# Native sparse attention on eight cores: probabilities scaled by diagonal products, and half of the transposed tiles copied by VectorE

### What is the reference?

```python
csim = where(cmask, einsum('bhgid,bhjd->bhgij', qg, ck) * scale, NEG)
c_out = einsum('bhgij,bhjd->bhgid', softmax(csim), cv)       # 127 compressed keys
imp = softmax(concat([-1000, csim[..., 1:].mean(axis=2)]))[..., 1:]
sel_val, sel_idx = top_k(imp, 4)                             # four blocks of 16 keys
fsim = where(fmask, einsum(fq, fk) * scale, NEG)             # selected blocks + own
f_out = einsum(softmax(fsim), fv)
ssim = where(smask, einsum(sqw, skc) * scale, NEG)           # window of 64
s_out = einsum(softmax(ssim), svc)
out = gates[..., 0:1]*c_out + gates[..., 1:2]*f_out + gates[..., 2:3]*s_out
```

### What was edited?

VectorE no longer multiplies the probabilities. ScalarE's exponentials write bf16 P, Pw (window) and Pc (compressed) directly; VectorE makes three 128x128 diagonal matrices of gate/sum per head, and TensorE multiplies each P tile with the diagonal, which transposes and scales in one product; the window part is added by a second product into the same PSUM tile (two more products per head). The transposed tiles are now f32 in PSUM, so a batch holds 4 tiles instead of 8; even batches are copied by ScalarE, odd ones by VectorE, into six buffers instead of three. The mean of the compressed scores over four heads comes from products accumulated in PSUM instead of a VectorE reduction. TensorE's window scores move behind the products with V, and those are interleaved with the transposes two batches apart. VectorE's copies of head h-1 stand at the end of its round for head h.

```diff
@@ -581,11 +586,15 @@
         t.matmul(self.psS[:, sl:sl + 512], self.idb[:, :],
                  self.cmask[:, tau * 128:(tau + 1) * 128].unsqueeze(1)
                  .to_broadcast([128, G, 128]), start=True, stop=False)
+        t.matmul(self.psS[:, sl + 512:sl + 640], self.idb[:, :],
+                 self.cmask[:, tau * 128:(tau + 1) * 128], start=True, stop=False)
         for g in range(G):
-            mm = t.matmul(self.psS[:, sl + g * 128:sl + (g + 1) * 128],
-                          self.qb[kvh % 2][:, g * TOK + tau * 128:
-                                           g * TOK + (tau + 1) * 128],
-                          self.ckT[:, kvh * 128:(kvh + 1) * 128],
+            q = self.qb[kvh % 2][:, g * TOK + tau * 128:g * TOK + (tau + 1) * 128]
+            ck = self.ckT[:, kvh * 128:(kvh + 1) * 128]
+            t.matmul(self.psS[:, sl + g * 128:sl + (g + 1) * 128], q, ck,
+                     start=False, stop=(g == G - 1))
+            mm = t.matmul(self.psS[:, sl + 512:sl + 640], q, ck,
                           start=False, stop=(g == G - 1))
         mm.then_inc(self.s_sc, 1)
...
     def pe_ptr(self, t, h, b):
+        u, g = divmod(h, 4)
         n = self.tb0[h] + b
+        nt = self.n_tiles(h)
+        dg, P = self.dg[h % 2], self.P[h % 2]
         if b == 0:
             t.wait_ge(self.s_p, h + 1)
         if n >= 2:
-            t.wait_ge(self.s_te, n - 1)
-        bank = self.bk[4 + n % 2][:, :].bitcast(BF16)
-        for k in range(8 * b, min(8 * b + 8, self.n_tiles(h))):
-            ins = t.transpose(bank[:, (k % 8) * 128:(k % 8 + 1) * 128],
-                              self.P[h % 2][:, k * 128:(k + 1) * 128],
-                              self.idb[:, :])
+            t.wait_ge(self.s_te[n % 2], n // 2)
+        for k in range(4 * b, min(4 * b + 4, nt)):
+            out = self.bk[4 + n % 2][:, (k % 4) * 128:(k % 4 + 1) * 128]
+            if k == 0:
+                ins = t.matmul(out, self.Pc[u % 2][:, g * 128:(g + 1) * 128],
+                               dg[0][:, :], start=True, stop=True)
+                continue
+            ins = t.matmul(out, P[:, (k - 1) * 128:k * 128], dg[1][:, :],
+                           start=True, stop=(k < nt - 2))
+            if k >= nt - 2:
+                o = g * 256 + (k - nt + 2) * 128
+                ins = t.matmul(out, self.Pw[u % 2][:, o:o + 128], dg[2][:, :],
+                               start=False, stop=True)
         ins.then_inc(self.s_tb, 1)
...
@@ -740,23 +763,17 @@
                 self.pe_comp(t, u + 1)
             if h + 1 < NH:
                 self.pe_fine(t, h + 1)
+            nb = self.n_batch(h - 1) if h >= 1 else 0
+            for b in range(min(2, nb)):
+                self.pe_ptr(t, h - 1, b)
+            if fill[1]:
+                self.pe_q(t, qg, fill[0], fill[1])
+            for b in range(nb):
+                self.pe_pv(t, h - 1, b)
+                if b + 2 < nb:
+                    self.pe_ptr(t, h - 1, b + 2)
             if g == 3 and u + 1 < NU:
                 self.pe_window(t, u + 1)
-            if h >= 1:
-                nb = self.n_batch(h - 1)
-                self.pe_ptr(t, h - 1, 0)
-                if nb > 1:
-                    self.pe_ptr(t, h - 1, 1)
-            if fill[1]:
-                self.pe_q(t, qg, fill[0], fill[1])
-            if h >= 1:
-                self.pe_pv(t, h - 1, 0)
-                if nb > 2:
-                    self.pe_ptr(t, h - 1, 2)
-                if nb > 1:
-                    self.pe_pv(t, h - 1, 1)
-                if nb > 2:
-                    self.pe_pv(t, h - 1, 2)
...
@@ -813,7 +831,9 @@
         k = h % 2
         c = 0 if tau < 4 else 1
         s.wait_ge(self.s_tt, h + 1)
-        s.activation(self.S[k][:, 0:KT], self.S[k][:, 0:KT], ACT.Exp, scale=-1.0,
+        if h >= 2:
+            s.wait_ge(self.s_tb, self.tb0[h - 1])
+        s.activation(self.P[k][:, 0:KT], self.S[k][:, 0:KT], ACT.Exp, scale=-1.0,
                      bias=self.fmin[k][:, c:c + 1],
                      accum_out=self.sums[par][:, 3 * g + 1:3 * g + 2]
                      ).then_inc(self.s_ex, 1)
...
@@ -821,9 +841,12 @@
     def act_window(self, s, u):
         par = u % 2
         s.wait_ge(self.s_wm, u + 1)
+        if u >= 2:
+            s.wait_ge(self.s_tb, self.tb0[4 * (u - 1)])
         for g in range(G):
-            w = self.Ssl[:, g * 256:(g + 1) * 256]
-            s.activation(w, w, ACT.Exp, scale=-1.0, bias=self.wmin[:, g:g + 1],
+            c = slice(g * 256, (g + 1) * 256)
+            s.activation(self.Pw[par][:, c], self.Ssl[:, c], ACT.Exp, scale=-1.0,
+                         bias=self.wmin[:, g:g + 1],
                          accum_out=self.sums[par][:, 3 * g + 2:3 * g + 3]
                          ).then_inc(self.s_we, 1)
...
@@ -841,13 +864,14 @@
     def act_ptr(self, s, h):
         for b in range(self.n_batch(h)):
             n = self.tb0[h] + b
-            nk = min(8, self.n_tiles(h) - 8 * b)
+            if n % 2 == 1:
+                continue
+            nk = min(4, self.n_tiles(h) - 4 * b)
             s.wait_ge(self.s_tb, n + 1)
-            if n >= 3:
-                s.wait_ge(self.s_pv, n - 2)
-            s.copy(self.PT[n % 3][:, 0:nk * 128],
-                   self.bk[4 + n % 2][:, :].bitcast(BF16)[:, 0:nk * 128]
-                   ).then_inc(self.s_te, 1)
+            if n >= 6:
+                s.wait_ge(self.s_pv, n - 5)
+            s.copy(self.PT[n % 6][:, 0:nk * 128], self.bk[4][:, 0:nk * 128]
+                   ).then_inc(self.s_te[0], 1)
...
@@ -941,20 +965,15 @@
         if u >= 1:
             v.wait_ge(self.s_ce, u)
         for g in range(G):
-            ins = v.tensor_scalar(
+            v.tensor_scalar(
                 self.cs[:, g * 128:(g + 1) * 128],
                 self.psS[:, sl + g * 128:sl + (g + 1) * 128], -SCALE, BIG,
                 op0=ALU.mult, op1=ALU.min, accum_out=self.cmin[:, g:g + 1])
-        ins.then_inc(self.s_sl, 1)
-        v.drain()
-        v.tensor_reduce(
-            self.imp[:, 0:127],
-            self.cs[:, :].rearrange("p (g b) -> p b g", g=G)[:, 0:127, :],
-            axis=AX, op=ALU.add)
-        v.drain()
-        v.tensor_reduce(self.r1[:, 0:1], self.imp[:, :], axis=AX, op=ALU.min)
-        v.drain()
-        v.tensor_scalar(self.r1[:, 0:1], self.r1[:, 0:1], 0.25, None, op0=ALU.mult)
+        v.tensor_scalar(
+            self.imp[:, 0:127], self.psS[:, sl + 512:sl + 639], -0.25 * SCALE, 1000.0,
+            op0=ALU.mult, op1=ALU.min, accum_out=self.r1[:, 0:1]
+            ).then_inc(self.s_sl, 1)
         v.drain().then_inc(self.s_ca, 1)
...
@@ -1017,35 +1036,34 @@
         ins.then_inc(self.s_sl, 1)
         v.drain().then_inc(self.s_wm, 1)
-    def dve_scale(self, v, h):
+    def dve_diag(self, v, h):
         u, g = divmod(h, 4)
         kvh, tau = divmod(u, NT)
-        k = h % 2
-        par = u % 2
-        P, S = self.P[k], self.S[k]
-        last = 256 * tau
         v.wait_ge(self.s_ex, h + 1)
         v.wait_ge(self.s_we, h + 1)
-        w = self.Ssl[:, g * 256:(g + 1) * 256]
         if h >= 2:
             v.wait_ge(self.s_tb, self.tb0[h - 1])
-        v.reciprocal(self.rec[:, :], self.sums[par][:, 3 * g:3 * g + 3])
+        v.reciprocal(self.rec[:, :], self.sums[u % 2][:, 3 * g:3 * g + 3])
         v.drain()
         o = tau * 96 + (kvh * G + g) * 3
-        v.tensor_tensor(self.prd[:, :], self.rec[:, :], self.gates[:, o:o + 3],
-                        op=ALU.mult)
-        v.drain()
-        v.tensor_scalar(w, w, self.prd[:, 2:3], None, op0=ALU.mult)
-        if tau >= 1:
-            v.tensor_scalar(P[:, 128:128 + last], S[:, 0:last], self.prd[:, 1:2], None,
-                            op0=ALU.mult)
-        v.tensor_scalar(P[:, 0:128], self.Pc[par][:, g * 128:(g + 1) * 128],
-                        self.prd[:, 0:1], None, op0=ALU.mult)
-        v.drain()
-        v.scalar_tensor_tensor(P[:, 128 + last:384 + last], S[:, last:last + 256],
-                               self.prd[:, 1:2], w,
-                               op0=ALU.mult, op1=ALU.add)
+        for b in range(3):
+            v.tensor_scalar(self.dg[h % 2][b][:, :], self.idb[:, :],
+                            self.rec[:, b:b + 1], self.gates[:, o + b:o + b + 1],
+                            op0=ALU.mult, op1=ALU.mult)
         v.drain().then_inc(self.s_p, 1)
+    def dve_ptr(self, v, h):
+        for b in range(self.n_batch(h)):
+            n = self.tb0[h] + b
+            if n % 2 == 0:
+                continue
+            nk = min(4, self.n_tiles(h) - 4 * b)
+            v.wait_ge(self.s_tb, n + 1)
+            if n >= 6:
+                v.wait_ge(self.s_pv, n - 5)
+            v.tensor_copy(self.PT[n % 6][:, 0:nk * 128], self.bk[5][:, 0:nk * 128]
+                          ).then_inc(self.s_te[1], 1)
...
@@ -1091,7 +1109,7 @@
             if h < NH:
                 self.dve_fine(v, h)
             if h >= 1:
-                self.dve_scale(v, h - 1)
```

(31 more changed lines are left out.)

### Where does the old version spend its time?

The page is one execution under the profiler, slowest core; times in us unless marked ns, Lnnn a source line. Parts: engine busy times, 40 slices in busy tenths (PEclk is TensorE's granted clock), DMA queues, the critical chain, the costliest instruction groups (busy, mean ns, idle before and its releaser), DMA issues.

```text
span 5758.7 us, 75060 instructions; the slowest of 8 cores (5706.7 to 5758.7 us)
## 1 busy us (share of the span) xinstructions
PE 4757.1 (83%) x25288; PEld 2268.8 (39%) x25288; DVE 2804.5 (49%) x6079; ACT 1683.1 (29%) x3219; POOL 147.6 (3%) x281
## 2 busy tenths in 40 slices
PE   4999996767767767656999999999964999699995
PEld 1444443433434434433444444444422444233332
DVE  0104317777777877874223144443264655444442
ACT  0110014555555555553001111111132111333333
POOL 0000000000000000000000000000000000000000
PEclk8999997888888888868999999999986999899997
DMA  9343441111111011113768677778478578535456
GB/s 153 57 70 71 86 70 28 28 28 28 34 20 35 19 36 28 28 57 79 152 148 212 133 179 179 179 177 97 87 206 192 120 158 179 142 77 112 92 119 197
DMA packets 184501, 589.25 MB, mean 102 GB/s; under 512 B 50880, under 2 KB 69952, under 8 KB 143040
## 3 DMA queue, kind: packets, MB, share of 16 engines
q0 software_dynamic: 39888, 272.68, 28.3%
q1 hardware_dynamic: 143088, 309.67, 18.0%
q10 hardware_dynamic: 1152, 2.10, 0.1%
HBM read 759.53 MB, written 97.52 MB: 149 GB/s over the span
## 4 chain that ended last, share of the span: by engine, by line
PE 58%; DVE 14%; DMA 10%; DVEq 9%; issue 5%; ACT 2%; another core or an unknown queue 1%; SPq 0%; ACTq 0%; POOL 0%; POOLq 0%
PE ps L1543 18%; PE ps L1610 10%; PE ps L499 8%; PE ps L1641 5%; PE ps L534 4%; DMA vbias<-b 3%; PE ps L567 3%; DMA res<-y 3%; DVEq L1001 2%; DVE sS L1002 2%; DVEq L1044 2%; PE ps L1587 2%; DVE sP L1045 2%; DMA bmc<-bm_scr 1%; DMA y_out<-yb 1%
## 5 line engine op out<-in xcount | busy, mean ns | idle before, releaser
L1543 PE MATMUL ps<-wr,xT 128*128 128x512 bf16 x6144 | 1408.5, 386 | 33.1 <-DMA wr<-w 21.5
L1543 PEld LDWEIGHTS ps<-wr,xT 128*128 128x128 bf16 x6144 | 606.3, 99 | 754.4 <-issue 83.7
L1610 PE MATMUL ps<-pfm,wr 128*128 128x512 bf16 x2752 | 596.5, 379 | 0.8 <-ACT pfm L1775 0.8
L567 PE MATMUL ps<-xall,fr 128*128 128x512 bf16 x2048 | 525.5, 412 | 0.0
L499 PE MATMUL ps<-xall,fr 128*128 128x512 bf16 x2048 | 465.1, 389 | 72.4 <-DMA xall<-xt 37.2
L848 ACT COPY pT<-ps 128x1024 bf16<-128x1024 bf16 (+2 forms) x448 | 327.2, 767 | 460.3 <-PE ps L645 459.4
L1610 PEld LDWEIGHTS ps<-pfm,wr 128*128 128x128 bf16 x2752 | 268.4, 98 | 322.1 <-issue 1.3
L645 PE MATMUL ps<-idb,sP 128*128 128x128 bf16 x2560 | 230.7, 246 | 170.6 <-DVEq L1048 170.5
L1953 DVE SCALAR_TENSOR_TENSOR act<-ps,b1s,sg 128x512 bf16<-128x512 f32 x172 | 128.9, 750 | 448.0 <-PE ps L1610 339.1
L1842 DVE TENSOR_TENSOR wr<-wr,ps 128x512 bf16<-128x512 bf16 x256 | 175.3, 685 | 351.8 <-PE ps L1498 349.2
L816 ACT ACTIVATE sS<-sS,fmin 128x256 f32<-128x256 f32 (+7 forms) x256 | 321.1, 1254 | 82.9 <-DVEq L1006 81.5
(11 more groups left out here) (166 smaller groups left out, 5148.7 us busy)
## 6 DMA issues: line engine op xcount, KB each, us to landing
wr<-w POOLq DMA_DIRECT2D x96, 1024.0 KB, 20.0
msk<-maskT SPq DMA_DIRECT2D x32, 2048.0 KB, 10.4
wr<-v POOLq DMA_DIRECT2D x51, 1024.0 KB, 8.2
y<-yst SPq DMA_DIRECT2D x144, 256.0 KB, 2.4
yb<-y SPq DMA_DIRECT2D x24, 1536.0 KB, 8.7
fr<-wq POOLq DMA_DIRECT2D x32, 1024.0 KB, 8.3
res<-y SPq DMA_DIRECT2D x128, 256.0 KB, 3.4
wr<-u POOLq DMA_DIRECT2D x20, 896.0 KB, 7.2
```

The costliest lines, as they stand in the source:

```text
L567: mm = t.matmul(self.q_bank(qg)[:, :], self.front_piece(w)[:, kc * 128:(kc + 1) * 128], self.x_own(kc, half * 512, half * 512 + 512), star ...
L1543: mm = t.matmul(ps[:, :], self.xT[kc // 16][:, o:o + 128], self.ring[w % 8][:, kl * 512:(kl + 1) * 512], start=(kc == 0), stop=(kc == KC - 1))
L1610: mm = t.matmul(self.bk[2 * (h % 2) + gu][:, :], self.ring[w % 8][:, o:o + 128], self.pfm[:, rc * TOK + th * 512: rc * TOK + (th + 1) * 51 ...
```

### How fast was the old version?

| what | value |
|---|---|
| time, median of 3 | 5749.85 us |
| the profiled execution's own time | 5760.27 us |
| its span on the slowest core | 5758.7 us |
| VectorE busy over the whole span | 2804.5 us (49%) |
| TensorE busy over the whole span | 4757.1 us (83%) |
| transposes L645: first and last start | 883.4 and 2668.1 us |
| L1002 VectorE scale and minimum of the fine scores | x256, mean 1021 ns |
| L848 ScalarE copy of transposed tiles | x448, mean 767 ns, 327.2 us |
| L645 TensorE transposes | x2560, mean 246 ns |

### What was predicted before the run?

VectorE was taken to set the pace, busy 1,173 of 1,500 us from 1,000 to 2,500 us. Of a net 0.9 us saved per head, 0.7 would arrive, 180 to 190 us, giving 5,565 us, range 5,450 to 5,680.

### Did it help?

Change in run time: +1.8%.

The changed kernel is slower: the ratio of its time to that of the kernel before is 1.018, with a 95% interval from 1.0136 to 1.0224, so it is not settled whether the loss is over 2%. It took 5,852 and 5,845 us, the kernel before 5,741 and 5,750 us. In some executions the cores of one half of the chip show a lower granted clock and take longer; unless a lower clock is named, times and spans given here are of the other cores and executions, and for the first experiment, where every execution had it, of cores 0 to 3.

What follows compares the result with a forecast made beforehand.

Steps and rivals of the forecast that it cites:

- The gain in VectorE's work: VectorE in attention: work removed less diagonals and copies added, net 0.9 us per head, 230 us over 256 heads.
- The copies came as counted: VectorE's added copies from PSUM: one and a half per head of 3.3 tiles on average, 0.9 us per head.
- the diagonals dearer: VectorE's three added 128x128 products per head: each below 280 ns, together 0.55 us per head.
- The 500 us: VectorE, 1,000 to 2,500 us: scaling passes, fused add, reductions, gate product and their gaps removed, about 2.35 us per head.
- The gain of 1.1 us per head in narrow tiles: Attention heads with narrow tiles: they keep their full gain of about 1.1 us.
- The chain of waits for the widest tiles: Widest heads: fine scores 2.7, diagonals 0.9, two batches 0.55, Q projection 2.54, remaining batches with a copy 1.8; 8.5 us.
- The mean gain of 0.7 us per head: All attention heads: what arrives of the net saving on average, 180 to 190 us in total.
- The strongest counter case: Tau from 3: copies waiting behind Q projection chain the engines, 0.8 us per head more; near 5,700 us; within 2%: 0.21.
- The Q projection: TensorE, tau of 3 and more: batches from the third on lie behind 2.54 us of it, and VectorE's copies wait.

Runs made afterwards that it cites:

- the first experiment: The changed kernel with ScalarE copying every batch of transposed tiles and VectorE none; attention took 1,617.0 us, and cores 0 to 3 spanned 5,528.5 to 5,549.6 us.

### Why was the prediction wrong?

The prediction was 5,565 us, a gain of 185; the changed kernel took 5,845 and 5,852 us, a loss of about 103. The main cause of the slowdown is that VectorE copies every second batch of transposed tiles. With the copies given back to ScalarE and all else of the change kept, attention took 1,617.0 us instead of 1,894.7 (1,779.7 before the change), and cores 0 to 3 spanned at most 5,549.6 us, against 5,758.7 before the change and 5,850.6 after it. So the rest of the change, the diagonals in it, is a gain. With ScalarE copying and VectorE made to work as long at the same places without waiting, attention took 1,699.6 us. So about 83 of the 278 us are the work of the copies, and about 195 us the order: VectorE waits in its own program for a batch that TensorE makes late, and what TensorE needs next from VectorE stands behind that wait. In a wide head traced from copy to copy the two engines take turns around a ring of 10.4 us in which neither is the bottleneck. The copies slow the kernel before too: with its odd batches copied by VectorE (and the window scores moved as in the change) it took 5,869 to 5,893 us.

This follows the Trainium skill, "PSUM — Partial Sum Buffer", section "Engine vs sequencer instructions": the queues of ScalarE, VectorE and GpSimdE are strictly first in, first out. The trace agrees: VectorE's copies idled 376.5 us in all, and in the traced head the next scores had been ready for 7 us when VectorE came out of its wait and read them. Ahead of the first part of the scores VectorE idled only 3.5 us in 256 heads: they were there whenever their turn came.

The Trainium skill, "TensorEngine Tiling (Array Packing)", section "PSUM Bottleneck", advises using both ScalarE and VectorE to empty PSUM. It speaks of tiled products, and here the measurement decides: with ScalarE alone, busy 1,052 of 1,630 us, attention took 1,617.0 us, with both 1,894.7.

Point by point:

- **The gain in VectorE's work, said to be 230 us over all heads, was too large.** Over the whole of attention VectorE's busy time fell by 149 us (1,390.8 to 1,242.0). The copies came as counted (213 us, 0.83 us per head; 0.9 was said), the diagonals dearer (195 us, 0.76 per head; 0.55 was said). The 500 us that the change was to remove in the stretch read also counted gaps, which are no busy time.
- **The gain of 1.1 us per head in narrow tiles was right** as a mean of tau 0 to 2, where the gains are 1.44, 1.08 and 0.65 us.
- **The chain of waits for the widest tiles, summed to 8.5 us, about what such a head took before, is the step that failed.** It went from fine scores and diagonals (made from 2,008.4 to 2,009.4 us in the trace) straight to the batches. The traced chain has 2.5 us in between, in which VectorE reads the compressed scores (2,009.7 to 2,010.9) and TensorE makes the second half of the next fine scores (2,011.05 to 2,011.9). This happens in the two of four heads in which VectorE reads window or compressed scores: at tau 5 and 6 they take 10.9 us, 7.9 before. For the other two the sum was about right: 8.7 us, 8.2 before. The means over all heads of tau 5 to 7 are 9.3 to 10.3 us.
- **The mean gain of 0.7 us per head** counted the narrow tiles' gain and nothing lost in the wide ones. The measured means give a gain for three of eight widths and a loss for five.
- **The strongest counter case said that the wait of VectorE's copies would join the engines into one chain from tau 3 on.** It named the mechanism, and losses do begin at tau 3. Its price of 0.8 us per head was too low. The count implied a gain of about 0.5 us per head at tau 3 to 7; they lost 1.4 on average, a difference of 1.8 to 1.9. It ended near 5,700 us, 150 short.
- **The Q projection was named as what VectorE waits behind.** It is on the ring (2.37 us of 10.4), but with it put behind the products with V the kernel took 5,926.7 us: it had filled the time of the first copies, and without it TensorE idled 289.7 us ahead of the first products with V in place of 106.7.
- **Other orders did not help enough.** Moving VectorE's copies behind the next fine scores gave 72 us of 278 back, and moving the reads of the window and compressed scores ahead of the diagonals lengthened attention to 2,039.2 us. No order tried of VectorE's program with the copies in it reached the kernel before.

Is it the clock instead? TensorE's granted clock in attention was 0.84 before, 0.87 in the changed kernel, 0.94 with ScalarE copying and 0.90 with the work without waits. But with ScalarE copying, one core whose granted clock was 0.84 during attention took 1,663.5 us for it, against 1,617.0 at 0.94. So the clock is at most about 46 of the 278 us, if the changed kernel reacts to it alike. With both at 0.84, attention is still 116 us shorter than before the change.

What stays open: how exactly the rest divides between work and waits, since the clock moved between those runs too; and the effect of the moved window scores and of the smaller batches alone, which was not measured.

### What carries over to other kernels?

Before work is moved to an engine because it has busy time to spare, follow one round of that engine's program: what would it wait for at the new place, and who waits for what stands behind it. Here VectorE had waited for TensorE mostly for scores, made early in TensorE's round. With one more wait, for the last batch of the round, the two ran in turns, and no engine was busy more than about 72% of the time. Count the ring for the widest round with everything between the two waits in it, and for each kind of round, not only the plainest. Try the copies first on the engine whose program has nothing urgent behind them.

### What did the runs show of the hardware that I had not expected?

A 128x128 bf16 product with two per-partition factors on VectorE took 311 ns, no less than the 280 ns of the former 128x128 product with an f32 input and one factor; three in a row took 0.76 us. And the mean granted clock of TensorE over attention differed between kernels that do nearly the same work: 0.84 before, 0.87 changed, 0.90 with the work without waits, 0.94 with all copies on ScalarE. What raised it was not tested. Its price could be read inside one execution: with all copies on ScalarE, attention took 1,617.0 us on a core at 0.94 and 1,663.5 us on one at 0.84.
